# A mixture-of-experts block with attention on 8 cores: the repeated last row of the expert weights is made on the chip by matmuls instead of loaded

## The chip, the cores and the metric

The kernel runs on the 8 cores of one Trainium2 chip. Every core computes one half of the rows of one of the 4 batches, and no core waits for another. The metric is the device time of the slowest core in microseconds (us), as the median of several executions of the whole kernel.

## The reference, cut to what matters

The input `x` is 4 batches of 1024 rows of 128 numbers. Three steps follow each other, each added to its own input: a feed-forward layer of 8 experts, a causal attention, and the same feed-forward layer again.

```python
x = x + 0.5 * ffn(layernorm(x))
x = x + attn(layernorm(x))          # causal, 128 wide, with its own layer norm behind it
x = x + 0.5 * ffn(layernorm(x))

# ffn(x), for 8 experts:
gate_logits = x @ Wg.T              # 8 numbers a row; the best two experts get softmax weights comb
for e in range(8):
    h = x @ W1[e].T + b1[e]         # 128 -> 512
    a, b = split(h)                 # 256 and 256
    out += ((a * sigmoid(b)) @ Wo.T + bo) * comb[..., e]
```

A layer norm without weights makes rows whose 128 values sum to zero. So the last value of a row is minus the sum of the other 127, and `x @ W1[e].T` is the sum over 127 values of `x[d] * (W1[e][:, d] - W1[e][:, 127])`. The kernel uses that: the 128th value of its rows is a constant 1, the 128th row of the weights holds the bias `b1`, and from each of the other 127 weight rows the last weight row is subtracted.

## The kernel before, in words

A core holds 8 tiles of 128 rows (`TILES`): 4 of its own and 4 of the other half of its batch, which it needs as keys. The first feed-forward layer runs over 8 tiles, the second over the 4 own ones, 12 "rows" in all. One product of one tile with one expert is a **beat**, and there are 96. The order of the first is (tile 0, expert 0), (1, 0), (0, 1), (1, 1), (0, 2), (1, 2), (0, 3), (1, 3), (2, 0), (0, 4) and so on: beats 0 to 5 need experts 0 to 2, beat 6 is the first with expert 3, beat 12 the first with expert 5.

A beat is three matmuls on TensorE, 128x512 each, since weights and rows are split in a high and a low part of a shorter format (lines 778 to 780): `w_h` by high rows, `w_l` by high rows, `w_h` by low rows. Then ScalarE takes the sigmoid of one half (`gate`, line 752) and VectorE multiplies it by the other (`gated`, lines 1115 and 1121). Four PSUM banks (`h`) hold results, so beat b waits for the `gated` of beat b - 4. GpSimd adds up the experts of a tile (lines 603 and 615).

The weights `w1` come by 8 transfers of one expert each, with two parts for each partition: the weights, and the last row, which is the same in all partitions. For each expert a **sub** subtracts the second part from the first (expert 0 on VectorE, line 978; experts 1 to 7 on GpSimd, line 584), a **wh** on ScalarE rounds the result (line 667), and a **wl** takes the rest (experts 0 to 4 on VectorE, line 953; 5 to 7 on GpSimd, line 590). A tile group's rows are prepared by `f_stat`, `f_mean` (VectorE, lines 988 and 993), `f_rs` (GpSimd, lines 564 and 566), `f_norm` (VectorE, line 997), `xT` (transposes on TensorE, line 788, then ScalarE line 662 and VectorE line 948) and `lg`, the router (TensorE lines 800 and 801, VectorE line 1028). Group 0 is tiles 0 and 1, group 1 is tiles 2 and 3, group 2 is tiles 4 to 7.

Every engine runs its queue in an order written out by hand. The tables `PE_STAGES`, `ACT_STAGES`, `DVE_STAGES` and `POOL_STAGES` say what an engine does after its part of a beat; stage -1 lies ahead of beat 0. Stage 13 of TensorE holds `M`, two short matmuls that need nothing but the parameters (line 825), so that their start marks when beat 13 is through. `BANK_USES` gives the order in which units use the four other PSUM banks; a unit waits until the one ahead of it in its bank has been read. TensorE begins with two matmuls on zeros (line 921) and puts six half as wide ones (`warm`, line 930) between its first steps.

Of the kernel before, what the change touches and what calls it, by code (L numbers as in the profile page):

```python
# [15 lines left out]
P = D = 128  # L28
# [39 lines left out]
RAW_BEATS = [(r, e) for r, e in BEATS if e < RAW_E[r] and (r < ROWS - 1 or e < LAST_DVE)]  # L68
SUB_DVE = [0]
SUB_POOL = [e for e in range(E) if e not in SUB_DVE]  # L70
LOW_POOL = [5, 6, 7]
LOW_DVE = [e for e in range(E) if e not in LOW_POOL]

# [41 lines left out]
def qv_parts(a):  # L115
# [23 lines left out]
PE_STAGES = {  # L139
# [44 lines left out]
ACT_STAGES = {  # L184
    -1: "wgh, wh 0, xT 0, wh 1, wh 2, sig 0",
    2: "wh 3",
    3: "xT 1",
    5: "wh 4",
    6: "wh 5",
    7: "wh 6",  # L190
    8: "wh 7, raw 0 0",
    9: "raw 1 0",
# [56 lines left out]
DVE_STAGES = {  # L249
    -1: "f_stat 0, wg_sub, f_mean 0, sub 0, wgl, f_norm 0, wl 0, xT 0, wl 1, lg 0, top 0, f_stat 1, below 0, f_mean 1, wl 2",  # L250
    0: "places 0",
    1: "f_norm 1, choose 0, w0 0",
    2: "wl 3",
    3: "w1 0, xT 1, w2 0",
    4: "w3 0",
    5: "w4 0, wl 4",
    6: "w5 0",
# [66 lines left out]
POOL_STAGES = {  # L324
    -1: "f_rs 0, sub 1, sub 2, sub 3, f_rs 1, sub 4, sub 5, sub 6, sub 7, wl 5, wl 6, f_rs 2, wl 7",
    7: "sums 2",
# [35 lines left out]
}  # L362
# [46 lines left out]
def build_program():  # L409
    nc = bass.Bass("TRN2", target_bir_lowering=False)  # L410

    def dram(name, shape, kind="ExternalInput"):
        return nc.dram_tensor(name, shape, F32, kind=kind).ap()

    x_in = dram("x", [P, X_AT + TILES * D])
    w1_in = dram("w1", [P, E, 2, H2])
    params_in = dram("params", [P, PARAMS])
    out = dram("out", [P, SLOTS, D], kind="ExternalOutput")

    with ExitStack() as ctx:  # L420
# [3 lines left out]
        def sem(name):  # L424
# [57 lines left out]

        later = w1_raw.rearrange("p e n h -> p (e n h)")
        probs = later[:, 0:SLOTS * TILES * P].rearrange("p (j k) -> p j k", j=SLOTS)
# [24 lines left out]
        read_out = {n: sem(f"read_out_{n}") for n in BANK_USES}  # L509
        params_done, wg_sub, wg_high, wg_ready, w1_high, low_dve, low_pool = map(  # L510
            sem, "params_in wg_sub wg_high wg_ready w1_high low_dve low_pool".split())
        x_done = [sem(f"x_in{n}") for n in range(len(X_LOADS))]
        w1_done = [sem(f"w1_in{e}") for e in range(E)]
        setup_pool, ones_done, sub_dve, sub_pool = map(sem, "setup_pool ones_done sub_dve sub_pool".split())
        const_r, sq_scaled = map(sem, "const_r sq_scaled".split())
# [42 lines left out]
        @block.gpsimd
        def _(pool):
# [20 lines left out]

            def sub(e):

                pool.wait_ge(w1_done[e], 16)
                pool.tensor_tensor(w1_raw[:, e, 0, :], w1_raw[:, e, 0, :], w1_raw[:, e, 1, :], ALU.subtract)\  # L584
                    .then_inc(sub_pool, 1)
# [72 lines left out]
        def _(act):  # L658
# [107 lines left out]
        def _(pe):  # L766
# [161 lines left out]
            def keep_warm(n):  # L928
# [13 lines left out]
        def _(dve):  # L942
# [352 lines left out]
```

## Time and profile before

| | |
|---|---|
| time, median of 3 runs | 148.66 us (148.21 to 149.15) |
| span of the profiled execution, slowest core | 146.4 us |
| spans of the 8 cores | 143.5 to 146.4 us |
| TensorE busy with matmuls | 118.6 us (81%) |
| VectorE busy | 108.4 us (74%) |
| ScalarE busy | 86.4 us (59%) |
| GpSimd busy | 76.4 us (52%) |
| read from memory | 5.45 MB, all in the first 22 us |

The profile shows one execution. Its span runs from the first to the last instruction of a core. The page gives no time of its own for that execution; what lies around the span is taken as the difference to the median, 148.66 - 146.4 = 2.3 us. Busy shares are means over stages with different limits, so the stage that is changed has to be read by itself: it ends some 30 us into the span.

### The profile page before, as it was taken

The numbers are of one execution on the slowest core, as the hardware profiler recorded it, in microseconds if no ns is written. First come the engines' busy times: TensorE is split into PE (matmuls) and PEld (weight loads), VectorE is DVE, ScalarE is ACT, GpSimd is POOL, SyncE is SP. The second block draws the span as 40 slices with busy tenths as digits, with TensorE's granted clock in tenths as the row PEclk, the third lists the DMA queues.
The fourth block names the chain that finished last, engine by engine and source line by source line (L and its number), as shares of the span: only waits on it lengthen the run. The fifth ranks groups of instructions, "written<-read, shape, count | busy, mean of one in ns | idle before, by whom it ended". The sixth has DMA issues, their size and how long they took to land.

```text
span 146.4 us, 2901 instructions; the slowest of 8 cores (143.5 to 146.4 us)
## 1 busy us (share of the span) xinstructions
PE 118.6 (81%) x542; PEld 88.7 (61%) x542; DVE 108.4 (74%) x373; ACT 86.4 (59%) x225; POOL 76.4 (52%) x101
## 2 busy tenths in 40 slices
PE   5759839999696879998959598965996798979744
PEld 2258627886484448876728474843764686568443
DVE  0268997699799989978574696953895299998941
ACT  4033544787776444424959635399568987678420
POOL 3236872464189991579354446650222167867900
PEclk9999985799999999999999999999999999999968
DMA  4999970000000000000000000000000000000011
GB/s 84 197 302 323 318 265 1 2 4 0 0 4 0 0 0 0 7 2 0 0 0 0 4 0 0 0 2 0 4 2 0 2 0 2 0 4 4 0 36 36
DMA packets 2321, 5.89 MB, mean 40 GB/s; under 512 B 256, under 2 KB 1024, under 8 KB 2304
## 3 DMA queue, kind: packets, MB, share of 16 engines
q1 hardware_dynamic: 2304, 5.71, 13.5%
q8 instruction: 5, 0.08, 0.2%
q14 instruction: 12, 0.10, 0.2%
HBM read 5.45 MB, written 0.26 MB: 39 GB/s over the span
## 4 chain that ended last, share of the span: by engine, by line
PE 40%; issue 21%; DVE 17%; ACT 12%; DMA 5%; POOL 2%; DVEq 1%; SPq 1%; ACTq 0%; POOLq 0%
PE h L778 10%; PE h L779 8%; PE h L780 8%; DMA w_raw<-w 5%; ACT gate L752 5%; DVE gated L1121 3%; DVE w_l L953 2%; ACT L752 2%; PE bank_S L888 2%; PE bank_S L818 1%; DVE gated L1115 1%; ACT L745 1%; ACT w_raw L745 1%; DVE g_sum L1151 1%; DVE chosen L1058 1%
## 5 line engine op out<-in xcount | busy, mean ns | idle before, releaser
L778 PE MATMUL h<-w_h,xT_h 128*128 128x512 f32 x96 | 43.3, 451 | 6.4 <-DVE gated L1121 2.9
L752 ACT ACTIVATE gate<-h 128x256 f32<-128x256 f32 x96 | 35.4, 382 | 17.6 <-PE h L780 17.0
L615 POOL TENSOR_TENSOR gated<-gated 128x512 f32<-128x512 f32 x27 | 34.6, 1284 | 12.8 <-ACT gated L724 6.1
L779 PE MATMUL h<-w_l,xT_h 128*128 128x512 f32 x96 | 39.1, 407 | 0.0
L780 PE MATMUL h<-w_h,xT_l 128*128 128x512 f32 x96 | 38.9, 405 | 0.0
L1121 DVE SCALAR_TENSOR_TENSOR gated<-h,comb,gate 128x256 f32<-128x256 f32 x56 | 25.4, 471 | 6.2 <-ACT gate L752 5.9
L778 PEld LDWEIGHTS h<-w_h,xT_h 128*128 128x128 f32 x96 | 19.0, 198 | 12.5 <-issue 9.8
L780 PEld LDWEIGHTS h<-w_h,xT_l 128*128 128x128 f32 x96 | 18.8, 196 | 4.6
L779 PEld LDWEIGHTS h<-w_l,xT_h 128*128 128x128 f32 x96 | 18.9, 197 | 2.2
L1115 DVE TENSOR_TENSOR gated<-h,gate 128x256 f32<-128x256 f32 x40 | 16.1, 415 | 4.6 <-ACT gate L752 4.6
L724 ACT ACTIVATE gated<-gated,comb 128x256 f32<-128x256 f32 x34 | 16.5, 504 | 3.8 <-DVE comb_sum L1105 3.6
L584 POOL TENSOR_TENSOR w_raw<-w_raw 128x512 f32<-128x512 f32 x7 | 8.8, 1277 | 4.5 <-DMA w_raw<-w 4.5
L603 POOL TENSOR_TENSOR gated<-gated 128x1024 f32<-128x1024 f32 x3 | 7.3, 2426 | 6.1 <-ACT gated L724 5.9
L564 POOL TENSOR_TENSOR f_var_eps<-f_mean_var,ln_eps 128x1 f32<-128x1 f32 (+2 forms) x7 | 1.6, 234 | 13.1 <-DVE f_mean_var L993 13.1
L667 ACT ACTIVATE w_h<-w_raw 128x512 fp32r<-128x512 f32 x8 | 5.0, 626 | 5.4 <-DVE w_raw L978 3.4
L564 POOL TENSOR_TENSOR a_var_eps<-a_mean_var,ln_eps 128x2 f32<-128x2 f32 (+1 forms) x5 | 1.1, 223 | 13.0 <-DVE a_mean_var L993 13.0
L745 ACT ACT_TABLE_LOAD x5 | 6.4, 1283 | 1.3 <-DVE neg_max L1201 1.3
L988 DVE BATCH_NORM_STATS2 f_stats<-ident_x 128x6 f32<-128x128 f32 x12 | 3.0, 282 | 4.0 <-DMA ident_x<-x 3.9
L997 DVE TENSOR_SCALAR w_raw<-ident_x,a_mean_var,a_rstd 128x128 f32<-128x128 f32 x8 | 5.1, 672 | 1.0 <-POOL a_rstd L566 0.9
L953 DVE TENSOR_TENSOR w_l<-w_raw,w_h 128x512 fp32r<-128x512 f32 x5 | 4.9, 985 | 1.3 <-ACT w_h L667 1.3
L997 DVE TENSOR_SCALAR xn<-ident_x,f_mean_var,f_rstd 128x127 f32<-128x127 f32 x12 | 5.6, 499 | 0.3 <-POOL f_rstd L566 0.2
L590 POOL TENSOR_TENSOR w_l<-w_raw,w_h 128x512 fp32r<-128x512 f32 x3 | 3.9, 1289 | 3.5 <-ACT w_h L667 3.5
(200 smaller groups left out, 221.0 us busy)
## 6 DMA issues: line engine op xcount, KB each, us to landing
w_raw<-w SPq DMA_DIRECT2D x8, 512.0 KB, 10.2
params_rows<-params SPq DMA_DIRECT2D x1, 641.0 KB, 15.2
ident_x<-x SPq DMA_DIRECT2D x1, 256.0 KB, 13.6
out<-ident_x SPq DMA_DIRECT2D x4, 64.0 KB, 1.6
ident_x<-x SPq DMA_DIRECT2D x1, 200.0 KB, 2.8
ident_x<-x SPq DMA_DIRECT2D x1, 128.0 KB, 9.8
```

The source lines that it names most:

```text
L584: pool.tensor_tensor(w1_raw[:, e, 0, :], w1_raw[:, e, 0, :], w1_raw[:, e, 1, :], ALU.subtract)\
L615: ins = pool.tensor_tensor(g[:, 0:2, :], g[:, 0:2, :], g[:, e:e + 2, :], ALU.add)
L724: act.activation(gated[:, r % G_RING, e, :], gated[:, r % G_RING, e, :], ACT.Copy, scale=comb[:, r, e:e + 1])\
L745: act.activation(probs[:, j, 4 * c * P:4 * c * P + w], bank[BANK["sc", j, c]][:, 0:w], ACT.Exp, bias=neg_max[:, j:j + 1], accum_out=row_su ...
L752: act.activation(gate[:, b % RING, :], h_bank[b % RING][:, H:2 * H], ACT.Sigmoid).then_inc(gate_done, 1)
L778: pe.matmul(dst, a_h, b_h, start=True, stop=False)
L779: pe.matmul(dst, a_h, b_l, start=False, stop=False)
L780: return pe.matmul(dst, a_l, b_h, start=False, stop=True)
L953: dve.tensor_tensor(w1_l[:, e, :], w1_raw[:, e, 0, :], w1_h[:, e, :].bitcast(F32), ALU.subtract)\
L997: return dve.tensor_scalar(dst, src, mv[:, t, 0:1], rstd[:, t:t + 1], ALU.subtract, ALU.mult)
L1115: dve.tensor_tensor(gated[:, r % G_RING, e, :], h_bank[b % RING][:, 0:H], gate[:, b % RING, :], ALU.mult)\
L1121: dve.scalar_tensor_tensor(out=gated[:, r % G_RING, e, :], in0=h_bank[b % RING][:, 0:H], scalar=comb[:, r, e:e + 1], in1=gate[:, b % RING, :],
```

## The change

The second part of `w1` is no longer loaded. A transfer of 16 KB brings the last rows of all 8 experts into one partition. For each expert one matmul (**last e**, fp32, 128x512, with a contraction over that one partition) multiplies a row of 127 values -1 and one 0 by it, so that a PSUM bank holds minus the last row in 127 partitions. VectorE then adds the bank to the loaded weights. All 8 of these subs are VectorE's; wl 1 and wl 3 go from VectorE to GpSimd. The eight matmuls take banks S, U and G in turn. Six warm matmuls go. The orders of the engines in the first beats are rewritten; `f_stat 1` and `f_mean 1` stand behind beat 3 of VectorE instead of ahead of beat 0.

```diff
 PE_STAGES = {
-    -1: "warm 0, xT 0, warm 1, warm 2, warm 3, lg 0",
-    2: "warm 4, warm 5",
+    -1: "last 0, last 1, last 2, xT 0, last 3, last 4, last 5, lg 0, last 6",
+    1: "last 7",
     4: "xT 1",
 ACT_STAGES = {
-    -1: "wgh, wh 0, xT 0, wh 1, wh 2, sig 0",
-    2: "wh 3",
-    3: "xT 1",
-    5: "wh 4",
-    6: "wh 5",
-    7: "wh 6",
-    8: "wh 7, raw 0 0",
+    -1: "wgh, wh 0, xT 0, wh 1, wh 2, wh 3",
+    1: "wh 4, sig 0",
+    2: "wh 5",
+    3: "wh 6",
+    4: "wh 7",
+    5: "xT 1",
+    8: "raw 0 0",
 DVE_STAGES = {
-    -1: "f_stat 0, wg_sub, f_mean 0, sub 0, wgl, f_norm 0, wl 0, xT 0, wl 1, lg 0, top 0, f_stat 1, below 0, f_mean 1, wl 2",
-    0: "places 0",
-    1: "f_norm 1, choose 0, w0 0",
-    2: "wl 3",
-    3: "w1 0, xT 1, w2 0",
-    4: "w3 0",
-    5: "w4 0, wl 4",
+    -1: "f_stat 0, wg_sub, f_mean 0, sub 0, wgl, f_norm 0, sub 1, wl 0, xT 0, sub 2, lg 0, top 0, sub 3, wl 2",
+    0: "sub 4, below 0",
+    1: "sub 5, places 0",
+    2: "sub 6, wl 4",
+    3: "sub 7, f_stat 1, f_mean 1, choose 0, w0 0",
+    4: "f_norm 1, w1 0, w2 0",
+    5: "xT 1, w3 0, w4 0",
 POOL_STAGES = {
-    -1: "f_rs 0, sub 1, sub 2, sub 3, f_rs 1, sub 4, sub 5, sub 6, sub 7, wl 5, wl 6, f_rs 2, wl 7",
+    -1: "f_rs 0, wl 1, wl 3, f_rs 1, wl 5, wl 6, wl 7, f_rs 2",
 BANK_USES = {
-    "S": "xT 2, lg 2, ...
-    "U": "bw, ...
-    "G": "gT 5, ...
+    "S": "last 0, last 3, last 6, xT 2, lg 2, ...
+    "U": "last 1, last 4, last 7, bw, ...
+    "G": "last 2, last 5, gT 5, ...
...
             load_x(0)
+            sp.dma_start(last_rows, last_in).then_inc(last_done, 16)
             for e in range(E):
                 load_w1(e)
...
+            pool.memset(minus_ones[:, 0:P - 1], -1.0).then_inc(minus_done, 1)
+            pool.memset(minus_ones[:, P - 1:P], 0.0).then_inc(minus_done, 1)
...
+            def last_row(e):
+
+                pe.wait_ge(last_done, 16)
+                pe.wait_ge(minus_done, 2)
+                end(pe.matmul(begin("last", e)[:, :], minus_ones[:, :], last_rows[:, e, :], start=True, stop=True), "last", e)
...
             def sub(e):
 
+                unit = ("last", e)
                 dve.wait_ge(w1_done[e], 16)
-                dve.tensor_tensor(w1_raw[:, e, 0, :], w1_raw[:, e, 0, :], w1_raw[:, e, 1, :], ALU.subtract)\
-                    .then_inc(sub_dve, 1)
+                dve.wait_ge(written[BANK[unit]], USE[unit] + 1)
+                dve.tensor_tensor(w1_raw[:, e, :], bank[BANK[unit]][:, :], w1_raw[:, e, :], ALU.add)\
+                    .then_inc(read_out[BANK[unit]], 1)
```

## Rows read from the trace of the kernel before

**Rows 1.** Spans and mean granted TensorE clock, two of eight cores.

```profile
core 4: 146.4 us, clock 0.965
core 6: 143.5 us, clock 1.000
```

**Rows 2.** The chain that ended last, 1 to 40 us: start, us, what.

```profile
1.97 7.35 DMA w_raw<-w
```

**Rows 3.** Waits of TensorE, 0 to 50 us: total us, times, longest.

```profile
PE bank_T L788 <- DVE xn L997: 3.7, 2, 2.4
PE h L778 <- DVE w_l L953: 1.7, 1, 1.7
```

**Rows 4.** Timeline of TensorE, core 4: start, us, engine, line, operation.

```profile
1.80 3.75 PE L921 MATMUL h<-warm_rows 128*128 128x512 f32 x4 [1.80 <-POOL minus_half L647]
5.35 1.06 PE L930 MATMUL h<-warm_rows 128*128 128x256 f32 x2
8.84 0.66 PE L788 MATMUL bank_T<-ident_x,xn 128*128 128x128 f32 x2 [2.43 <-DVE xn L997]
...
12.56 0.77 PE L778 MATMUL h<-w_h,xT_h 128*128 128x512 f32 x1
...
19.24 0.48 PE L778 MATMUL h<-w_h,xT_h 128*128 128x512 f32 x1
...
21.90 0.77 PE L778 MATMUL h<-w_h,xT_h 128*128 128x512 f32 x1 [1.71 <-DVE w_l L953]
...
23.31 0.63 PE L778 MATMUL h<-w_h,xT_h 128*128 128x512 f32 x1
...
24.59 0.63 PE L778 MATMUL h<-w_h,xT_h 128*128 128x512 f32 x1
...
27.86 0.39 PE L778 MATMUL h<-w_h,xT_h 128*128 128x512 f32 x1
...
28.55 0.39 PE L778 MATMUL h<-w_h,xT_h 128*128 128x512 f32 x1
```

**Rows 5.** Timeline of TensorE, core 0, the first warm matmul.

```profile
5.23 0.59 PE L930 MATMUL h<-warm_rows 128*128 128x256 f32 x2
```

**Rows 6.** Timeline of VectorE, core 4.

```profile
4.52 0.25 DVE L993 BATCH_NORM_AGGREGATE f_mean_var<-f_stats 128x2 f32<-128x6 f32 x2
7.41 0.69 DVE L978 TENSOR_TENSOR w_raw<-w_raw 128x512 f32<-128x512 f32 x1 [2.64 <-DMA w_raw<-w]
...
8.09 0.59 DVE L997 TENSOR_SCALAR xn<-ident_x,f_mean_var,f_rstd 128x127 f32<-128x127 f32 x2
...
13.29 0.24 DVE L1034 MAX8 top<-logits 128x8 f32<-128x8 f32 x2
13.44 0.47 DVE L988 BATCH_NORM_STATS2 f_stats<-ident_x 128x6 f32<-128x128 f32 x2
...
15.28 0.41 DVE L1115 TENSOR_TENSOR gated<-h,gate 128x256 f32<-128x256 f32 x1
...
16.36 2.45 DVE L997 TENSOR_SCALAR xn<-ident_x,f_mean_var,f_rstd 128x127 f32<-128x127 f32 x2 [0.17 <-POOL f_rstd L566]
...
37.99 0.68 DVE L948 TENSOR_TENSOR xT_l<-bank_S,xT_h 128x512 fp32r<-128x512 f32 x1
```

**Rows 7.** Timeline of GpSimd, core 4.

```profile
5.25 0.71 POOL L566 TENSOR_TENSOR f_rstd<-f_var_eps,minus_half 128x2 f32<-128x2 f32 x1
...
16.23 4.97 POOL L584 TENSOR_TENSOR w_raw<-w_raw 128x512 f32<-128x512 f32 x4
```

**Rows 8.** The page's groups of ScalarE: busy, mean ns, idle before.

```profile
L752 ACT ACTIVATE gate<-h 128x256 f32<-128x256 f32 x96 | 35.4, 382 | 17.6 <-PE h L780 17.0
...
L667 ACT ACTIVATE w_h<-w_raw 128x512 fp32r<-128x512 f32 x8 | 5.0, 626 | 5.4 <-DVE w_raw L978 3.4
```

**Rows 9.** Timeline of TensorE, M behind beat 13, core 6.

```profile
28.18 0.38 PE L825 MATMUL bank_T<-params_rows 128*128 128x128 f32 x2
```

**Rows 10.** The same on core 4.

```profile
30.65 0.38 PE L825 MATMUL bank_T<-params_rows 128*128 128x128 f32 x2
```

More of the change, by code:

```diff
@@ L68 @@
 RAW_BEATS = [(r, e) for r, e in BEATS if e < RAW_E[r] and (r < ROWS - 1 or e < LAST_DVE)]
-SUB_DVE = [0]
-SUB_POOL = [e for e in range(E) if e not in SUB_DVE]
-LOW_POOL = [5, 6, 7]
+LOW_POOL = [1, 3, 5, 6, 7]
 LOW_DVE = [e for e in range(E) if e not in LOW_POOL]
@@ L415, in build_program @@
     x_in = dram("x", [P, X_AT + TILES * D])
-    w1_in = dram("w1", [P, E, 2, H2])
+    w1_in = dram("w1", [P, E, H2])
+    last_in = dram("w1_last", [1, E, H2])
     params_in = dram("params", [P, PARAMS])
@@ L441, in build_program @@
         expert_no = sb("expert_no", [P, 4, E])
-        w1_raw = sb("w1_raw", [P, E, 2, H2])
+        w1_both = sb("w1_both", [P, 2, E, H2])
+        w1_raw, last_rows = w1_both[:, 0], w1_both[0:1, 1]
+        minus_ones = sb("minus_ones", [1, P])
         w1_h = sb("w1_h", [P, E, H2], F32R)
@@ L481, in build_program @@
         a_rstd = sb("a_rstd", [P, TILES])
-        later = w1_raw.rearrange("p e n h -> p (e n h)")
+        later = w1_both.rearrange("p n e h -> p (n e h)")
         probs = later[:, 0:SLOTS * TILES * P].rearrange("p (j k) -> p j k", j=SLOTS)
@@ L509, in build_program @@
         read_out = {n: sem(f"read_out_{n}") for n in BANK_USES}
-        params_done, wg_sub, wg_high, wg_ready, w1_high, low_dve, low_pool = map(
-            sem, "params_in wg_sub wg_high wg_ready w1_high low_dve low_pool".split())
+        params_done, wg_sub, wg_high, wg_ready, w1_high, low_dve, low_pool, last_done = map(
+            sem, "params_in wg_sub wg_high wg_ready w1_high low_dve low_pool w1_last_in".split())
         x_done = [sem(f"x_in{n}") for n in range(len(X_LOADS))]
         w1_done = [sem(f"w1_in{e}") for e in range(E)]
-        setup_pool, ones_done, sub_dve, sub_pool = map(sem, "setup_pool ones_done sub_dve sub_pool".split())
+        setup_pool, ones_done, minus_done = map(sem, "setup_pool ones_done minus_done".split())
         const_r, sq_scaled = map(sem, "const_r sq_scaled".split())
@@ L542, in load_w1 @@
             def load_w1(e):
-                sp.dma_start(w1_raw[:, e, :, :], w1_in[:, e, :, :]).then_inc(w1_done[e], 16)
+                sp.dma_start(w1_raw[:, e, :], w1_in[:, e, :]).then_inc(w1_done[e], 16)
             load_x(0)
+            sp.dma_start(last_rows, last_in).then_inc(last_done, 16)
             for e in range(E):
@@ L579, in y_rstd_of @@
                 rstd(y_mv, y_var, y_rstd, j, j + 1, y_rs)
[L581 to L585, printed above, removed]
             def w_low(e):
                 pool.wait_ge(w1_high, e + 1)
-                pool.tensor_tensor(w1_l[:, e, :], w1_raw[:, e, 0, :], w1_h[:, e, :].bitcast(F32), ALU.subtract)\
+                pool.tensor_tensor(w1_l[:, e, :], w1_raw[:, e, :], w1_h[:, e, :].bitcast(F32), ALU.subtract)\
                     .then_inc(low_pool, 1)
@@ L651, in _ @@
             pool.wait_ge(setup_pool, 3)
-            stages = {"f_rs": f_rstd_of, "a_rs": a_rstd_of, "y_rs": y_rstd_of, "sub": sub, "wl": w_low, "sums": sums,
+            stages = {"f_rs": f_rstd_of, "a_rs": a_rstd_of, "y_rs": y_rstd_of, "wl": w_low, "sums": sums,
                       "tile_sums": tile_sums, "g_total": g_total, "resid": residual, "add_bfc": add_bfc}
@@ L664, in w_high @@
             def w_high(e):
-                act.wait_ge(sub_pool if e in SUB_POOL else sub_dve, (SUB_POOL if e in SUB_POOL else SUB_DVE).index(e) + 1)
-                act.activation(w1_h[:, e, :], w1_raw[:, e, 0, :], ACT.Copy).then_inc(w1_high, 1)
+                unit_read(act, "last", e)
+                act.activation(w1_h[:, e, :], w1_raw[:, e, :], ACT.Copy).then_inc(w1_high, 1)
             def router_high():
@@ L932, in _ @@
             pe.wait_ge(x_done[0], 16)
-            stages = {"xT": xT, "lg": router, "gT": gT, "dn": down, "M": wqk_of, "bw": beta_wfc,
+            stages = {"last": last_row, "xT": xT, "lg": router, "gT": gT, "dn": down, "M": wqk_of, "bw": beta_wfc,
                       "aT": aT, "qv": qv_of, "sc": scores, "pT": pT, "pv": pv, "yT": yT, "fc": fc, "warm": keep_warm,
@@ L952, in w_low @@
                 dve.wait_ge(w1_high, e + 1)
-                dve.tensor_tensor(w1_l[:, e, :], w1_raw[:, e, 0, :], w1_h[:, e, :].bitcast(F32), ALU.subtract)\
+                dve.tensor_tensor(w1_l[:, e, :], w1_raw[:, e, :], w1_h[:, e, :].bitcast(F32), ALU.subtract)\
                     .then_inc(low_dve, 1)
@@ L1269 @@
     w1_t = np.concatenate([w1.transpose(2, 0, 1)[:D - 1], np.asarray(L0_ffn_b1)[None]])
-    w1_last = np.concatenate([np.broadcast_to(w1[None, :, :, D - 1], (D - 1, E, H2)), zero])
     wg_t = np.concatenate([wg.T[:D - 1], zero[:, :, 0]])
     wg_last = np.concatenate([np.broadcast_to(wg[None, :, D - 1], (D - 1, E)), zero[:, :, 0]])
-    shared = {"w1": np.ascontiguousarray(np.stack([w1_t, w1_last], axis=2))}
+    shared = {"w1": np.ascontiguousarray(w1_t), "w1_last": np.ascontiguousarray(w1[None, :, :, D - 1])}
     weights = [np.asarray(L0_attn_Wq).T, np.asarray(L0_attn_Wk).T, np.asarray(L0_attn_Wv), np.asarray(L0_attn_Wfc),
```

6 rows, old and new, of the table BANK_USES are left out of this document.

## The prediction

> **What bounds the kernel now.** I read the cores first. Their spans run from 143.5 to 146.4 us, and core 4 sets the time [rows 1]. The change lies in the first 30 us, so the first question is whether time won or lost there reaches the end. The start of M answers it: on core 6 it is 28.18 us and the span 143.5, on core 4 it is 30.65 and 146.4 [rows 1, 9, 10]. From M to the end that is 115.3 and 115.8 us. A core that reaches M 2.5 us later ends 2.9 us later, so a shift before M is carried through nearly in full.
>
> Next, what sets M. The chain begins with the weights of expert 1, which land 7.35 us after their issue [rows 2], but that is only how it begins. TensorE's own timeline shows beat 0 at 12.56, beat 5 at 19.24, beat 6 at 21.90 [rows 4], and its waits show why: 3.7 us for `xn` (the transposes of tile groups 0 and 1) and 1.7 us for `w_l` of expert 3 [rows 3]. Between 15 and 22 us VectorE prepares weights and rows one after the other, and TensorE waits for it. From 27.86 on, beats follow at 0.69 us (28.55 less 27.86) [rows 4], TensorE's own pace. So until about 22 us the queue of VectorE is the bound, with what it waits for.
>
> Two things make that queue slow. Normalising tile group 1 took 2.45 us at 16.36, where group 0 took 0.59 at 8.09 [rows 6]: GpSimd ran four subs without a pause from 16.23 on, 1.24 us each [rows 7], and VectorE came between them. And TensorE's clock: beats step by 1.28 us (23.31 to 24.59) until about 27.8, then by 0.69 [rows 4], the two levels of 1.2 and 2.4 GHz. Beats 6 to 10 on core 4 are at the low one after the waits before them, 5.9 us from 21.90 to 27.86 [rows 4].
>
> **Traffic.** Each expert's transfer is halved, 2 of 5.45 MB go, and weights should land earlier: half of the data between 4 and 13 us. It is worth little. Sub 0 began at 7.41 on VectorE, when its data came [rows 6], and in the new order it must also wait for a matmul that ends at about 7.1. The later subs come after that at VectorE's pace, by which time I take the data to be there.
>
> **The eight matmuls.** The trace has no matmul over a single partition. The nearest rows are the warm matmuls on zeros, fp32 and 128x512: two of them take 1.80 to 5.35 us, 1.78 each at the low level [rows 4], and half of that, 0.89, at the high one. I bound one between nothing and 1.78 and take 1.78 for the first and 0.87 to 0.89 for the others. The nearest rows differ from it only in the depth of the contraction. The high level needs a reason: the old kernel let TensorE pause between 6.4 and 8.84 us, and core 4 was still low at 5.35 (1.06 for a 256-wide one), while core 0, without a pause yet, was high at 5.23 (0.59) [rows 4, 5]. The new queue has no pause until past 10 us.
>
> If time went with the depth of the contraction, these matmuls would be free, and the sum below would shrink by at most some 2 us, since VectorE's queue stays as it is.
>
> The Trainium skill (TensorE: Matmul & The Clock Gate, Why this matters for your kernels) measured that a matmul with a contraction of 32 takes the same time as one of 128. By that rule the price is that of the warm rows, though no row here shows it.
>
> **The subs.** One took 0.69 us from SBUF [rows 6]. From PSUM the nearest row is `xT_l`, 128x512, 0.68 us [rows 6]; I take 0.65 for a step in a row of them. Seven come to VectorE and two wl leave it, net +5 x 0.65 = 3.3 us of work, in just the stretch where it is the bound; all GpSimd subs (7 x 1.28) go. What VectorE gains is freedom from that collision, if GpSimd is idle at the right time.
>
> The Trainium skill (SBUF — State Buffer, Who interferes with whom) says that a VectorE instruction with at most one SBUF input stays out of GpSimd's way. The `gated` row of 0.41 with one PSUM input agrees [rows 6]; by that rule no new sub is slowed by GpSimd, and the sum has none slowed.
>
> **The new chain, core 4.** TensorE: last 0 ends 7.1, last 2 at 8.85, just when xT 0 stood before (8.84) [rows 4]. VectorE: sub 0 from 7.3 to 8.0, `xn` to 8.7, sub 1 9.35, wl 0 10.0, xT_l 10.4, sub 2 11.1. Now TensorE: last 5 shares bank G with last 2, so it waits for sub 2 and ends 12.1, and the router behind it 12.7. VectorE takes router and top two (0.5 us, 13.29 onwards in the old trace [rows 6]) and only then sub 3, at 14.2, for which last 6 waits in bank S: 15.2. Beat 0 starts at 15.2, not 12.56: +2.6.
>
> Then VectorE: beat 0 is through at 15.9 and its gate (0.38 [rows 8]) at 16.6; gated 0 17.0, sub 4 17.6, below 18.3, gated 1 18.7, sub 5 19.3, places 19.5. Meanwhile last 7 waits for sub 4 and holds beat 2 until 18.8; gate 2 is out at 20.1. Gated 2 20.5, sub 6 21.1, wl 4 21.8, gated 3 22.2, sub 7 22.8, `f_stat 1` (0.47 [rows 6]) and `f_mean 1` 23.6. GpSimd needs 1.2 us, as from the mean's end at 4.77 to the end of `f_rstd` at 5.96 [rows 6, 7]: 24.8. Before, gated 0 started at 15.28 and this `xn` could start at 16.36; now 24.9 [rows 6].
>
> What is queued behind `f_rs 1` on GpSimd is wl 5, 6 and 7, and ScalarE's wh (0.63 each [rows 8]) are ready for all three, so GpSimd again starts 1.3 us pieces back to back just as VectorE starts `xn`. That is the old collision, so I take 2.45 us for it again: xn ends 27.2, xT 1 27.4, beat 5 27.6, against 19.24. TensorE, which had beat 4 done by 21, has waited 6 us.
>
> **The sum.** Beat 5 comes 8.4 us later. The 1.7 us wait for `w_l` of expert 3 is gone, since wl 3 is done at 16. After so long a pause the low level starts with beat 5, not beat 6. So beat 5 costs 1.3, and the old stretch from 21.90 to M at 30.65, 8.75 us, is shortened by 0.6, as its low part begins one beat earlier: M at 27.6 + 1.3 + 8.75 - 0.6 = 37.1, that is +6.4. Carried on: 146.4 + 6.4 = 152.8 us of span, and with 2.3 around it **155.0 us** against 148.66.
>
> **Rivals.**
> 1. The collision at `f_norm 1` doesn't recur and the clock comes back sooner. Without it 2.45 becomes 0.6, -1.85; core 6 had no low stretch (M at 28.18 [rows 9]), so up to -2.5 more. 151 to 153 us. For it: start times of tenths of a microsecond decide it. Against: the order of the queues is the same as at 16.23.
> 2. The clock stays low over the eight matmuls, because the row of 16 KB lands late and leaves TensorE idle at 5.4, or because one-row matmuls don't raise it. Seven matmuls at 1.78 and not 0.88, of which two lie behind waits: +4 to +5.5, 159 to 160 us.
> 3. Faster: the VectorE queue is shorter than I count. What is on offer in the old kernel is 1.7 us for `w_l` 3, 1.85 of collision at `xn` and some 2.9 of low clock (half of 5.9), 6.4 in all [rows 3, 4, 6]. If `xn` of group 1 were ready before 19 us, these would come back less the 2.6 that beat 0 is late: some 3 us faster, 145.5. The point where it turns is `f_norm 1` ending at about 19; I have 27.2, since three more subs and a gated stand in front of it. Against it is the written order itself.
> 4. The weights land no earlier than before (expert 2 after 11 us). The chain waits a little at sub 1 and sub 2: +0.5 to +1, 155.5 to 156.
> 5. The later stages absorb part of the delay. VectorE and GpSimd collide elsewhere at other moments; 1 to 3 us, 152 to 154.
>
> **How the numbers follow.** The forecast with rival 4 has 0.55, the smaller losses (1 and 5) 0.22, rival 2 0.12, rival 3 0.06, and a result within 1% 0.05. The 1% is about what a measurement of this kernel tells from no change. The range goes from the low end of rival 1 to the high end of rival 2, 151.0 to 160.0; left out are the faster cases, the unchanged one and a few points of either tail. Slower by over 1%: 0.89; within 1%: 0.05; faster: 0.06.
>
> **What would show it.** In the new profile: last 0 to 2 at about 1.8, 0.9, 0.9 us; subs at 0.65 to 0.7; beat 0 near 15.2; `xn` of group 1 starting near 24.9, of 2.45 us; a TensorE wait of some 6 us ahead of xT 1; beat 5 near 27.6 and M near 37; from M to the end 115 us as before. It is wrong if VectorE reaches `f_stat 1` before 20 us, or if the rest after M is not 115.

## The result: 160.92 us, 8.1% slower

| | before | after |
|---|---|---|
| time, median | 148.71 us (148.21 to 149.15) | 160.92 us (160.79 to 160.94) |
| ratio after to before | | 1.081, 95% interval 1.078 to 1.0839 |
| spans of the 8 cores | 143.5 to 146.4 us | 154.2 to 159.4 us |
| TensorE, VectorE, ScalarE, GpSimd busy | 118.6, 108.4, 86.4, 76.4 us | 130.9, 107.5, 86.7, 70.0 us |
| read from memory | 5.45 MB | 3.37 MB |

The forecast was 155.0 with a range of 151.0 to 160.0: the sign was right, and the time lies 0.9 us above the range. VectorE and ScalarE are as busy as before. TensorE is busy for 12 us longer, which eight matmuls at the forecast price of about 8 us, less six warm ones, can't make. That is the first thing to read in this profile.

The cores of the kernel after, with span and granted clock (compare [rows 1]): this time core 2 is the slowest.

```profile
core 0: 154.2 us, clock 0.923
...
core 2: 159.4 us, clock 0.968
...
core 4: 155.8 us, clock 0.912
```

TensorE's timeline of the kernel after, core 2: start, duration, engine, line, operation.

```profile
1.96 3.75 PE L913 MATMUL h<-warm_rows 128*128 128x512 f32 x4 [1.96 <-POOL minus_half L633]
5.64 2.07 PE L772 MATMUL bank_S<-w_both,minus_ones 1*128 1x512 f32 x2
7.51 1.91 PE L772 MATMUL bank_U<-w_both,minus_ones 1*128 1x512 f32 x2
9.22 1.91 PE L772 MATMUL bank_G<-w_both,minus_ones 1*128 1x512 f32 x2
11.06 0.69 PE L780 MATMUL bank_T<-ident_x,xn 128*128 128x128 f32 x2
...
19.54 2.04 PE L772 MATMUL bank_S<-w_both,minus_ones 1*128 1x512 f32 x2 [1.43 <-DVE w_both L972]
21.51 0.80 PE L764 MATMUL h<-w_h,xT_h 128*128 128x512 f32 x1
22.11 0.63 PE L765 MATMUL h<-w_l,xT_h 128*128 128x512 f32 x1
...
24.91 2.04 PE L772 MATMUL bank_U<-w_both,minus_ones 1*128 1x512 f32 x2 [0.47 <-DVE w_both L972]
...
36.38 0.66 PE L780 MATMUL bank_T<-ident_x,xn 128*128 128x128 f32 x2 [5.46 <-DVE xn L991]
...
45.40 0.38 PE L817 MATMUL bank_T<-params_rows 128*128 128x128 f32 x2
```

One `last` is one row here (x2 are its two records). From last 1 to last 2 is 9.22 - 7.51 = 1.71 us, where I had taken 0.87 to 0.89. Every one of the eight is at the low level, and beat 0 too: its second matmul takes 0.63 us, not 0.39. (The first takes 0.80, but behind one of these fp32 matmuls it does so at either level, so the second is read throughout.) Beat 0 starts at 21.51 (forecast 15.2, before 12.56 [rows 4]), M at 45.40 (forecast 37.1, before 30.65 [rows 10]).

VectorE's timeline of the kernel after, core 2 (it answers to [rows 6]):

```profile
7.82 0.69 DVE L972 TENSOR_TENSOR w_both<-bank_S,w_both 128x512 f32<-128x512 f32 x1 [3.23 <-PE bank_S L772]
9.53 0.69 DVE L972 TENSOR_TENSOR w_both<-bank_U,w_both 128x512 f32<-128x512 f32 x1 [0.43 <-PE bank_U L772]
...
18.21 0.19 DVE L1022 TENSOR_REDUCE logits<-bank_T 128x16 f32<-128x32 f32 x1 [4.86 <-PE bank_T L793]
...
33.70 2.42 DVE L991 TENSOR_SCALAR xn<-ident_x,f_mean_var,f_rstd 128x127 f32<-128x127 f32 x2 [0.77 <-POOL f_rstd L556]
```

GpSimd's timeline of the kernel after, core 2 (it answers to [rows 7]):

```profile
33.56 3.71 POOL L574 TENSOR_TENSOR w_l<-w_both,w_h 128x512 fp32r<-128x512 f32 x3
```

Two things stand in these rows. VectorE, which I had as the bound, now waits for TensorE: 3.23 us for last 0 and 4.86 for the router. And the collision I forecast is there: GpSimd's three pieces start at 33.56, VectorE's normalisation between them takes 2.42 us, as 2.45 before. TensorE waits 5.46 us for it (forecast 6). On this core none of the waits of VectorE's subs is put down to a transfer; they name TensorE's banks. On cores 0, 5 and 7 the first sub does wait for its transfer (3.40 us on core 5), yet on 5 and 7 it starts at about 8.0, as good as here (7.82).

Core 4 of the same execution, TensorE's timeline:

```profile
7.00 1.02 PE L772 MATMUL bank_U<-w_both,minus_ones 1*128 1x512 f32 x2
7.85 1.02 PE L772 MATMUL bank_G<-w_both,minus_ones 1*128 1x512 f32 x2
...
10.39 1.91 PE L772 MATMUL bank_U<-w_both,minus_ones 1*128 1x512 f32 x2
...
16.38 2.04 PE L772 MATMUL bank_S<-w_both,minus_ones 1*128 1x512 f32 x2 [1.43 <-DVE w_both L972]
```

Here the level was high from about 7 us (0.85 from last 1 to last 2, as forecast) and low again from about 10, though TensorE had no pause in between. This core starts beat 0 3.1 us ahead of core 2 (18.36 against 21.51) and ends 3.6 us ahead of it (155.8 against 159.4).

### The profile page after: what moved, and what is told of

It is laid out like the page before. It is cut to its first block, busy times and chain, and to the rows that moved or that the text cites. A ratio compares the mean times of both kernels' runs of the same rounds, so it can differ in the third digit from the quotient of the medians.

```text
span 159.4 us, 2944 instructions; the slowest of 8 cores (154.2 to 159.4 us)
## 1 busy us (share of the span) xinstructions
PE 130.9 (82%) x546; PEld 91.3 (57%) x546; DVE 107.5 (67%) x378; ACT 86.7 (54%) x225; POOL 70.0 (44%) x98
## 3 DMA queue, kind: packets, MB, share of 16 engines
HBM read 3.37 MB, written 0.26 MB: 23 GB/s over the span
## 4 chain that ended last, share of the span: by engine, by line
PE 52%; issue 18%; DVE 15%; ACT 10%; POOL 2%; DVEq 1%; ACTq 0%; POOLq 0%
PE h L764 10%; PE h L766 9%; PE h L765 9%; ACT gate L738 4%; PE bank_S L772 4%; PE bank_U L772 3%; DVE gated L1115 3%; PE h L913 2%; PE bank_G L772 2%; DVE w_both L972 2%; ACT L738 1%; PE bank_S L880 1%; PE bank_S L810 1%; DVE g_sum L1145 1%; ACT L731 1%
## 5 line engine op out<-in xcount | busy, mean ns | idle before, releaser
L738 ACT ACTIVATE gate<-h 128x256 f32<-128x256 f32 x96 | 35.6, 384 | 28.3 <-PE h L766 27.7
L765 PE MATMUL h<-w_l,xT_h 128*128 128x512 f32 x96 | 39.8, 414 | 0.0
L766 PE MATMUL h<-w_h,xT_l 128*128 128x512 f32 x96 | 39.6, 413 | 0.0
L765 PEld LDWEIGHTS h<-w_l,xT_h 128*128 128x128 f32 x96 | 19.4, 202 | 2.5
L574 POOL TENSOR_TENSOR w_l<-w_both,w_h 128x512 fp32r<-128x512 f32 x5 | 6.2, 1265 | 13.2 <-ACT w_h L653 13.2
L653 ACT ACTIVATE w_h<-w_both 128x512 fp32r<-128x512 f32 x8 | 5.0, 629 | 10.5 <-DVE w_both L972 10.5
L772 PE MATMUL bank_S<-w_both,minus_ones 1*128 1x512 f32 x6 | 6.2, 1132 | 1.4 <-DVE w_both L972 1.4
L772 PE MATMUL bank_U<-w_both,minus_ones 1*128 1x512 f32 x6 | 5.9, 1078 | 0.5 <-DVE w_both L972 0.5
L780 PE MATMUL bank_T<-ident_x,xn 128*128 128x128 f32 x5 | 1.6, 407 | 5.5 <-DVE xn L991 5.5
L991 DVE TENSOR_SCALAR w_both<-ident_x,a_mean_var,a_rstd 128x128 f32<-128x128 f32 x8 | 5.2, 680 | 1.0 <-POOL a_rstd L556 0.9
```

Source lines behind the costliest of these rows:

```text
L738: act.activation(gate[:, b % RING, :], h_bank[b % RING][:, H:2 * H], ACT.Sigmoid).then_inc(gate_done, 1)
L772: end(pe.matmul(begin("last", e)[:, :], minus_ones[:, :], last_rows[:, e, :], start=True, stop=True), "last", e)
L991: return dve.tensor_scalar(dst, src, mv[:, t, 0:1], rstd[:, t:t + 1], ALU.subtract, ALU.mult)
```

## The experiments

All times are medians, ratios are to the kernel before on the same chip (148.3 to 148.4 us there). "M" is its start on the profiled core that ended last.

| experiment | time, us | ratio [95%] | M, us |
|---|---|---|---|
| e1 smaller transfers alone | 148.16 | 0.9964 [0.9925, 1.0003] | 28.99 |
| e2 after without its matmuls | 148.73 | 1.003 [0.9998, 1.0061] | 32.98 |
| e3 contraction over 128 | 153.32 | 1.031 [1.0252, 1.0369] | 38.18 |
| e4 warm matmuls between | 167.75 | 1.1302 [1.1265, 1.134] | 52.70 |
| e5 contraction over 8 | 161.44 | 1.0892 [1.0854, 1.093] | 45.90 |
| e6 contraction over 64 | 159.19 | none | 43.44 |
| e7 two short matmuls each | 152.39 | 1.0264 [1.0217, 1.0311] | 35.74 |
| e8 e7, xT 1 later | 153.91 | 1.0381 [1.0297, 1.0465] | 36.59 |
| e9 e7 with a fourth bank | 149.34 | 1.0047 [1.0013, 1.008] | 31.51 |
| e10 e9, norm 1 early | 145.41 | 0.9783 [0.9739, 0.9827] | 28.09 |
| e11 e2, norm 1 early | 147.21 | 0.9926 [0.99, 0.9953] | 31.85 |
| e12 e10, contraction over 8 | 148.17 | 0.9992 [0.9967, 1.0016] | 32.55 |

**e1, the traffic alone.** The kernel before with transfers of 256 KB; its subs subtract resident zeros, so the last row is not subtracted.

```diff
-    sp.dma_start(w1_raw[:, e, :, :], w1_in[:, e, :, :])
+    sp.dma_start(w1_raw[:, e, 0, :], w1_in[:, e, :])
-    tensor_tensor(w1_raw[:, e, 0, :], w1_raw[:, e, 0, :], w1_raw[:, e, 1, :], ALU.subtract)
+    tensor_tensor(w1_raw[:, e, 0, :], w1_raw[:, e, 0, :], warm[:, :], ALU.subtract)
```

> The kernel before with each expert's transfer halved to 256 KB and nothing else: every sub subtracts a resident tile of zeros and not the expert's last row, so that part of the computation is left out. It asks what the smaller transfers are worth alone. Theory (VectorE's queue and not the transfers sets the first 22 us): the first beat comes 1 to 2 us earlier, beat 6 hardly, and the time stays within 1 us of before, 147.5 to 149. Rival (the transfers were the bound): 2 to 4 us faster, 145 to 147.

Measured 148.16 us, inside the theory's range. The ratio is 0.9964, whose interval just takes in 1: earlier weights are worth 0.4%, 0.75% at most.

**e2, everything but the matmuls.** The orders of the kernel after; the warm matmuls are back, and the eight subs, all on VectorE, add zeros from SBUF (the last row is not subtracted).

```diff
-    -1: "last 0, last 1, last 2, xT 0, last 3, last 4, last 5, lg 0, last 6",
-    1: "last 7",
+    -1: "warm 0, xT 0, warm 1, warm 2, warm 3, lg 0",
+    2: "warm 4, warm 5",
...
-    dve.tensor_tensor(w1_raw[:, e, :], bank[BANK[unit]][:, :], w1_raw[:, e, :], ALU.add)
+    dve.tensor_tensor(w1_raw[:, e, :], warm[:, :], w1_raw[:, e, :], ALU.add)
```

> The changed kernel with its engine orders kept, but without the eight matmuls and their bank waits: the six warm matmuls stand where they stood before, and all eight subs on VectorE add a resident tile of zeros, so the last row isn't subtracted. It gives the price of the order and of VectorE's extra work by themselves. Theory (two causes, about equal: VectorE's order with the late norm of tile group 1, and the low clock in the one-row matmuls): 152 to 154. Rival A (the matmuls are the whole loss): 148 to 150. Rival B (the order is the whole loss): 158 to 161.

VectorE's timeline of e2, core 4:

```profile
13.88 1.25 DVE L969 TENSOR_TENSOR w_both<-warm_rows,w_both 128x512 f32<-128x512 f32 x1
```

The theory is refuted, and rival A's range (148 to 150) holds the 148.73 us. The new orders and seven more subs on VectorE show at M, 2.3 us after that of before (32.98 against 30.65), yet in the time they are 0.3% (0.4% against e1, which has the same smaller transfers). Where the 2.3 go is told below. One of these subs took 1.25 us beside a `wl` of GpSimd; in the kernel after no sub, from PSUM, is over 0.69 on any core.

**e3, the same matmuls with a contraction over 128 partitions.** The eight rows lie in partitions 0 to 7 of a tile of zeros, and a column of the identity, repeated 127 times, picks one. Everything else is the kernel after.

```diff
-    pe.matmul(bank, minus_ones[:, :], last_rows[:, e, :])
+    pe.matmul(bank[0:P - 1, :], ident[:, e:e + 1].to_broadcast([P, P - 1]), last_rows[:, :])
```

> The changed kernel with the same eight fp32 matmuls in the same places, but each contracts over all 128 partitions: the last rows lie in partitions 0 to 7 of a tile of zeros, and the stationary operand is a column of the identity repeated 127 times. Output and order are the same. Theory (a matmul over one partition doesn't hold TensorE's clock high, one over 128 does): the high level from about 7 us on, matmuls of 0.87 us, beat 0 near 15.2, M near 37, time 154 to 156. Rival (depth doesn't matter; the level is low for another reason): beat 0 on most cores near 21.5 and 160 to 161.5.

TensorE's timeline of e3, core 1:

```profile
5.34 1.90 PE L770 MATMUL bank_S<-last_rows,ident_x 128*127 128x512 f32 x2
7.05 1.05 PE L770 MATMUL bank_U<-last_rows,ident_x 128*127 128x512 f32 x2
7.94 1.02 PE L770 MATMUL bank_G<-last_rows,ident_x 128*127 128x512 f32 x2
...
28.50 0.66 PE L778 MATMUL bank_T<-ident_x,xn 128*128 128x128 f32 x2 [6.45 <-DVE xn L990]
```

VectorE's timeline of e3, core 1:

```profile
25.83 2.42 DVE L990 TENSOR_SCALAR xn<-ident_x,f_mean_var,f_rstd 128x127 f32<-128x127 f32 x2 [0.77 <-POOL f_rstd L557]
```

The time, 153.32 us, lies 0.7 us below the theory's range and far from the rival's. Ahead of the router this is the kernel that the prediction describes: the first row 1.71 (5.34 to 7.05), the next 0.89 (7.05 to 7.94). It isn't high throughout: on four of the eight cores, this one among them, the second matmul of beat 0 takes 0.63, on the other four 0.39 or 0.40. With a contraction over 128 partitions the kernel is 7.6 us faster than with one over a single one (153.32 against 160.92), though it computes no more of use.

**e5 and e6, a contraction over 8 and over 64.** As e3, with `[0:8]` or `[0:64]` for the partitions of both operands.

> The 128-deep kernel (153.3 us) with one edit: the eight matmuls contract over the 8 partitions that hold the rows and not over all 128. Tiles, transfers, orders and columns are the same. Theory (the depth of the contraction decides whether these matmuls hold TensorE's clock high): most cores stay at the low level until the experts' beats, beat 0 near 21, 160 to 162. Rival (it was another difference between the kernels: where the row lies, the repeated column as stationary operand, the wait of the transfer): 153 to 154.

> The same with 64 partitions, a step between. Theory (depth decides, more or less in proportion): somewhere between, 154 to 160, with the cores apart. Rival (any depth above a few rows is enough): 153 to 154. Either way the time of one matmul at one level should be that of the 128-deep one.

TensorE's timeline of e5, core 5:

```profile
5.49 2.07 PE L770 MATMUL bank_S<-last_rows,ident_x 8*127 8x512 f32 x2
7.36 1.91 PE L770 MATMUL bank_U<-last_rows,ident_x 8*127 8x512 f32 x2
```

TensorE's timeline of e6, core 2 and then core 7:

```profile
7.35 1.91 PE L770 MATMUL bank_U<-last_rows,ident_x 64*127 64x512 f32 x2
```

```profile
6.34 1.02 PE L770 MATMUL bank_U<-last_rows,ident_x 64*127 64x512 f32 x2
```

Over 8 it is the kernel after again, as the theory had it: 161.44 us, the second matmul of beat 0 at 0.63 on all cores, and beat 0 at 21.35 on three of them and some 18.2 on five. Since e5 has the stationary tile, the transfer and the subs of e3, none of these is the cause. Over 64 the cores part: beat 0 at 21.35 us on cores 0 to 3, and at 14.41 to 17.49 on the others. The spans of one execution differ by up to 6 us here, and which cores are ahead changes (in another execution core 4 alone, 153.6 us against 157.0 to 157.7), so e6 has no ratio; what counts are its rows.

**e4, warm matmuls between the one-row matmuls.** Six 256-wide warm matmuls of 128 partitions are put behind six of the eight.

```diff
-    -1: "last 0, last 1, last 2, xT 0, last 3, last 4, last 5, lg 0, last 6",
+    -1: "last 0, warm 0, last 1, warm 1, last 2, xT 0, warm 2, last 3, warm 3, last 4, warm 4, last 5, lg 0, warm 5, last 6",
```

> The changed kernel with its one-row matmuls kept and a warm matmul on zeros (128 deep, 256 wide) behind six of them. Theory (the one-row matmuls are what lets the clock down): the level comes up on more cores than before and the kernel is 2 to 4 us faster than the changed one in spite of 2.6 us more of TensorE work, 157 to 159. Rival (the level has another reason): the six matmuls are added at the low level, 0.85 each, about 5 us, 162 to 165.

TensorE's timeline of e4, core 3:

```profile
5.64 2.07 PE L772 MATMUL bank_S<-w_both,minus_ones 1*128 1x512 f32 x2
7.64 1.22 PE L922 MATMUL h<-warm_rows 128*128 128x256 f32 x2
8.80 2.07 PE L772 MATMUL bank_U<-w_both,minus_ones 1*128 1x512 f32 x2
...
28.75 0.63 PE L765 MATMUL h<-w_l,xT_h 128*128 128x512 f32 x1
```

Slower than theory (157 to 159) and rival (162 to 165) alike: both had priced a warm matmul too low. Each cost what it takes at the low level: 6.8 us for six, 1.14 each. Beat 0 is at the low level on all 8 cores (0.63). On cores 3 and 6 no row up to there is at the high one; on the other six the second row was (1.12 on core 0, at 7.40; in the kernel after only three cores had the high level for a while), but from 11 us on none. So deep matmuls in between, at this width, neither raised the level for good nor held it.

**e7, shorter matmuls.** From e3: the last rows are split once in a high and a low part of the shorter format, and an expert takes two matmuls of about 0.23 us (6.51 to 6.74 in e10 below), 0.46 in place of 0.89; three warm ones are back.

```diff
-    pe.matmul(to, of, last_rows[:, :], start=True, stop=True)
+    pe.matmul(to, of, last_h[:, :], start=True, stop=False)
+    pe.matmul(to, of, last_l[:, :], start=False, stop=True)
```

> The 128-deep kernel with the last rows split once into a high and a low part, so that each fp32 matmul (0.87 us at the high level) becomes two short ones in the format of the beats (0.23 each), and three warm matmuls to hold the clock. Theory (at the high level the matmuls cost their length, because each stands between VectorE's steps): the 4.6 us between the kernel without matmuls (148.7) and the 128-deep one (153.3) shrink to half or less, 149.5 to 151. Rival (the bank waits and the hops between engines cost it, not the length): 152 to 153.5.

Waits of TensorE in e7, core 6, up to 60 us (total, times, longest):

```profile
PE bank_T L790 <- DVE xn L1007: 7.0, 2, 6.4
...
PE bank_S L781 <- DVE w_both L988: 0.9, 1, 0.9
PE bank_G L781 <- DVE w_both L988: 0.9, 1, 0.9
PE bank_U L781 <- DVE w_both L988: 0.7, 1, 0.7
```

The rival's range (152 to 153.5) holds it. Halving the matmuls' time gave 0.9 us (153.32 to 152.39), and the intervals of the two ratios overlap, so even that isn't sure; the split itself adds an operation on ScalarE and one on VectorE. The waits say why it is so little: three of them wait for a sub to empty their bank, and xT 1 waits for VectorE as long as before.

**e8, xT 1 behind beat 7** on TensorE, ScalarE and VectorE, so that beats 5 to 7 don't stand behind it.

```diff
 PE_STAGES:  -    4: "xT 1"     +    7: "xT 1"
 ACT_STAGES: -    5: "xT 1"     +    7: "xT 1"
 DVE_STAGES: -    5: "xT 1, w3 0, w4 0"   +    5: "w3 0, w4 0"  ...  7: "xT 1, w6 0"
```

> The two-pass kernel with the transposes of tile group 1 behind beat 7 and not behind beat 4 on TensorE (ScalarE's and VectorE's parts likewise), since beat 8 is the first that needs them. Theory (TensorE stands still some 7 us in front of them with beats 5 to 7 ready): 2 to 4 us faster than the two-pass kernel, 146.5 to 148.5. Rival (VectorE's queue is full up to there anyway, and beats done earlier wait for it): within 1 us of the two-pass kernel.

VectorE's timeline of e8, core 7:

```profile
23.93 2.42 DVE L1007 TENSOR_SCALAR xn<-ident_x,f_mean_var,f_rstd 128x127 f32<-128x127 f32 x2 [0.77 <-POOL f_rstd L559]
...
29.31 0.42 DVE L951 TENSOR_TENSOR xT_l<-bank_T,xT_h 128x256 fp32r<-128x256 f32 x1
```

Both expectations were wrong: it made the kernel slower, by 1.5 us in the medians, though the two profiled executions (153.09 and 152.75) are only 0.3 us apart. TensorE does beats 5 to 7 sooner, but VectorE's chain is hardly moved: `xn` starts at 23.93 against 24.61 in e7 and `xT_l` at 29.31 against 30.15, each on the core that ended last. The wait of TensorE was only where VectorE's delay showed. Now TensorE waits 4.22 us ahead of the transposes and 2.86 behind them, beats 8 and 9 then go at the low level, and M comes at 36.59 and not 35.74.

**e9, a fourth bank.** From e7: last 3 uses the bank of `h` that beat 3 is the first to need, so the ring of lasts is S, U, G, V, and sub 4 goes ahead of beat 0.

```diff
-    "S": "last 0, last 3, last 6,   "U": "last 1, last 4, last 7,   "G": "last 2, last 5,
+    "S": "last 0, last 4, last 7,   "U": "last 1, last 5,   "V": "last 3",   "G": "last 2, last 6,
```

> The two-pass kernel (152.4 us) with a fourth bank for the spread rows (the last of the four that the beats use, free until beat 3), so that no matmul ahead of beat 0 waits for a sub of the same chain: last 3 takes the new bank, last 4 and 5 the banks of last 0 and 1, and the router no longer stands behind last 5's wait; sub 4 moves ahead of beat 0's product on VectorE. Theory (what is left of the matmuls' cost is the ring of three banks, which ties TensorE's queue to VectorE's): beat 0 comes near 12 and not 14.0, the time falls by 1.5 to 2.5 us, 150 to 151. Rival (what is left is the late first sub and the hops between engines, and VectorE's queue takes any gain back): within 0.7 us of 152.4.

VectorE's timeline of e9, core 6:

```profile
20.28 2.42 DVE L1011 TENSOR_SCALAR xn<-ident_x,f_mean_var,f_rstd 128x127 f32<-128x127 f32 x2 [0.77 <-POOL f_rstd L561]
```

Three microseconds (152.39 to 149.34), more than the 1.5 to 2.5 expected, from one more bank and the order that goes with it: last 5 and 6 no longer hold router and beat 0 until a sub is through. The collision at `xn` is still there, 4.3 us earlier than in e7 (24.61).

**e10, the norm of group 1 early.** From e9, VectorE's order only:

```diff
-    -1: "... top 0, sub 3, wl 2, sub 4",
-    0: "below 0",
-    1: "sub 5, places 0",
-    2: "sub 6, wl 4",
-    3: "sub 7, f_stat 1, f_mean 1, choose 0, w0 0",
-    4: "f_norm 1, w1 0, w2 0",
+    -1: "... top 0, sub 3, wl 2, f_stat 1, f_mean 1",
+    0: "below 0, sub 4",
+    1: "f_norm 1, places 0, sub 5",
+    2: "choose 0, w0 0, sub 6",
+    3: "wl 4, sub 7, w1 0",
+    4: "w2 0",
```

> The same with the norm of tile group 1 moved ahead on VectorE: its statistics ahead of beat 0, its normalising behind beat 1, where VectorE stood idle, and nothing of GpSimd behind it that could collide. Theory (the late norm is the second cost of the order): transposes of group 1 near 19 and not 27, the time 146.5 to 148.5, at or below the kernel before. Rival (in the kernel without matmuls the order cost next to nothing, so the late norm is taken back later): 149.5 to 151, as the four-bank kernel.

VectorE's timeline of e10, core 7, and below it TensorE's:

```profile
15.79 0.59 DVE L1011 TENSOR_SCALAR xn<-ident_x,f_mean_var,f_rstd 128x127 f32<-128x127 f32 x2
...
20.01 0.78 DVE L960 TENSOR_TENSOR w_l<-w_both,w_h 128x512 fp32r<-128x512 f32 x1
20.71 0.68 DVE L992 TENSOR_TENSOR w_both<-w_both,bank_S 127x512 f32<-127x512 f32 x1
```

```profile
6.51 0.40 PE L784 MATMUL bank_S<-last_l,pick 128*127 128x512 f32 x1
6.74 0.39 PE L783 MATMUL bank_U<-last_h,pick 128*127 128x512 f32 x1
...
15.68 0.47 PE L783 MATMUL bank_S<-last_h,pick 128*127 128x512 f32 x1 [2.50 <-DVE w_both L992]
```

145.41 us: 2.2% faster than the kernel before, with the whole of the change's computation, and faster than both kernels. `xn` starts at 15.79, in a stretch from 15.62 to 18.94 in which GpSimd is idle, and it takes 0.59 us. The theory's range began at 146.5, so the gain is larger than expected. What TensorE still waits for is 2.50 us for a bank, for last 7, and 1.0 us for `xT_l`.

**e11, the same early norm in e2**, without matmuls (the last row is not subtracted); **e12**, e10 with a contraction over 8.

```diff
-    pick[:, e:e + 1].to_broadcast([P, P - 1])
+    pick[0:E, e:e + 1].to_broadcast([E, P - 1])
-    pe.matmul(to, of, last_h[:, :], start=True, stop=False)
+    pe.matmul(to, of, last_h[0:E, :], start=True, stop=False)
```

> The kernel without matmuls (148.7 us, the last row not subtracted) with the same earlier norm. It tells whether the late norm costs anything by itself. Theory (it does, but behind the kernel's other limits): 1 to 3 us faster, 146 to 147.5. Rival (taken back by beat 24, as the 2 us between beat 13 and beat 24 were): 148 to 149.

> The best kernel so far (early norm, four banks, two short matmuls an expert, 145.4 us) with its matmuls contracting over the 8 partitions that hold the rows and not over 128. Theory (few-partition matmuls let TensorE's clock down wherever they fill its time): here they are short and stand between full-depth ones, so the low level lasts less long, but it is still seen in the first 16 us; 146.5 to 150. Rival (only long rows of such matmuls matter): within 0.7 us of 145.4.

VectorE's timeline of e11, core 0:

```profile
19.96 1.37 DVE L943 TENSOR_TENSOR w_l<-w_both,w_h 128x512 fp32r<-128x512 f32 x1
21.25 1.75 DVE L969 TENSOR_TENSOR w_both<-warm_rows,w_both 128x512 f32<-128x512 f32 x1
```

TensorE's timeline of e12, core 5:

```profile
7.34 0.63 PE L783 MATMUL bank_U<-last_h,pick 8*127 8x512 f32 x1
7.77 0.63 PE L784 MATMUL bank_U<-last_l,pick 8*127 8x512 f32 x1
...
16.20 0.63 PE L775 MATMUL h<-w_l,xT_h 128*128 128x512 f32 x1
```

Both times lie in the ranges of their theories. e11 is 1.8 us slower than e10, which does more. Its subs read SBUF alone, and `wl 4` and sub 7 take 1.37 and 1.75 us beside GpSimd, against 0.78 and 0.68 in e10. That this makes all of the 1.8 us isn't shown. e12 loses the gain of e10, 2.8 us, by the depth alone: steps of 0.43 (7.34 to 7.77) against 0.23, and beat 0 at the low level.

## Why the forecast was right in its sign and too low

**Where the 12.2 us come from.** Mean start over the 8 cores of some beats, from the timelines:

| | beat 0 | beat 18 | beat 24 | beat 95 |
|---|---|---|---|---|
| before | 11.5 | 33.4 | 40.1 | 134.7 |
| e1 | 10.2 | 32.0 | 38.7 | 134.6 |
| e2 | 10.1 | 35.6 | 40.7 | 134.9 |
| e3 | 14.4 | 39.9 | 45.0 | 139.6 |
| after | 20.5 | 47.3 | 52.4 | 146.6 |

At beat 24 the kernel after is 12.3 us late: 0.6 from order, subs and transfers (e2 less before), 4.3 from the eight matmuls at the high level and their banks (e3 less e2), 7.4 from the low level (after less e3). In the times it is 0.4 (148.73 less 148.33, the kernel before on that chip), 4.6 and 7.6. The split depends on what is taken away first: moving the norm ahead is worth 1.0% without the matmuls (e2 to e11) and 2.6% with them (e9 to e10), so part of the 4.6 may be the late norm, which costs more once the matmuls are there.

**Traffic and subs.** Right that the traffic is worth little (e1). The subs are 0.69 and 0.68 us (0.65 taken), none slowed by GpSimd, as forecast. The row I named for it was a poor one: the `gated` at 15.28 lies ahead of GpSimd's run of subs; the one at 20.09 lies in it and takes 0.36. And I worded it too widely: `xn` reads a single tile from SBUF and is stretched, so what the rows bear is that operations that read PSUM are not. I made VectorE's queue the main cost, and without the matmuls the queue costs 0.3% (e2).

**The step that failed: the price of the eight matmuls, rival 2 with its chance of 0.12.** I took the high level for all but the first, because the new queue gives TensorE no pause. The rows of core 4 and e3 against e5 show that this was no sufficient reason: without a pause, matmuls over 1 or 8 partitions left the level low or let it fall, and those over 128 had it high from the second on, up to the router. The Trainium skill (TensorE: Matmul & The Clock Gate, What's actually happening) says that the gate follows how busy TensorE has been; by that rule the level would have been high here, and the trace doesn't agree: TensorE was busy without a gap from 1.96 to 11.75 us in the rows of core 2, at 1.2 GHz. The rule that I had cited from the Trainium skill (TensorE: Matmul & The Clock Gate, Why this matters for your kernels), that a contraction over 32 takes as long as one over 128, agrees at equal level: over 1 partition a row takes 1.71 us at the low one, over 128 it is 1.71 too (e3, the first), and at the high one 0.85 and 0.89.

Rival 2 was also priced too low, at 4 to 5.5 us. It counted the eight matmuls alone; the router, xT 0 and beats 0 to 4 stood at the low level as well, and M came 7.2 us later (45.40 against 38.18 in e3).

**The new chain.** Where the level is nearly as assumed, e3, it held: `xn` at 25.83 (24.9 forecast) with 2.42 us (2.45), TensorE's wait 6.45 (6), xT 1 at 28.50 (27.4), M at 38.18 (37.1). So a mechanism that I had only worked out from the queues is there, 1 us later than I had it.

**The sum and what lies after M.** Two terms in it were too large. Around the span I took 2.3 us, from a median and a span of different executions; of the same execution it is 160.94 - 159.4 = 1.5. And from M to the end it is 159.4 - 45.4 = 114.0 us, not 115.75 (rival 5, in part). The balance: 155.0, + 8.3 at M, - 1.75 behind it, - 0.75 around it, gives 160.8. With the right level alone I'd have said about 162.

The 1.75 have a place. Between beats 18 and 24 before and e1 take 6.7 us, e2, e3 and after 5.1. In the kernel before, a small operation of VectorE started inside a double-width sum of GpSimd and ended only with it, and TensorE then waited for the `gated` behind it. Timelines of VectorE, GpSimd and TensorE of before, core 4:

```profile
35.09 2.17 DVE L1102 SCALAR_TENSOR_TENSOR comb<-exp_top,z_inv 128x16 f32<-128x16 f32 x1
```

```profile
34.86 2.37 POOL L603 TENSOR_TENSOR gated<-gated 128x1024 f32<-128x1024 f32 x1 [2.42 <-ACT gated L724]
```

```profile
37.82 0.47 PE L778 MATMUL h<-w_h,xT_h 128*128 128x512 f32 x1 [1.24 <-DVE gated L1115]
```

The same operation in the kernel after, core 2, VectorE:

```profile
49.27 0.17 DVE L1096 SCALAR_TENSOR_TENSOR comb<-exp_top,z_inv 128x16 f32<-128x16 f32 x1
```

It ends at 49.44, before GpSimd's sum begins there (49.59). In the kernel before, all eight cores have such an operation of over 2 us there; in the kernel after none. Each kernel whose mean I took that has the new orders takes 5.1 here, so it wins 1.6 us back, and that is where most of e2's 2.3 us at M went. That the collision is the cause rests on these rows and was not tried by itself. From beat 24 on the rest is 94.2 us (after), 94.6 (before, e3): carried in full, as forecast.

**Rivals 3 and 4.** Weights that come no earlier (4) played no part. The faster case (3) named its turning point, `f_norm 1` ending by about 19; e10 ends it at 16.4 and is 2.2% faster. The change as given ends it at 36.1.

**What stays open.** Why few-partition matmuls let the level down: the runs show that the depth decides, not how. Why some cores of one execution have the high level for a while (after, core 4) and others not, why four cores of e3 lose it for beat 0 though all wait as long ahead of it, and where between 64 and 128 partitions all would have it.

## What to carry to other kernels

A matmul's price and what it does to TensorE's clock are two questions: one that uses a few partitions takes the time of a full one, and in every kernel here it cost the matmuls around it their clock as well. Where such a matmul is wanted early, fill the contraction with zeros and give it enough PSUM banks that its reader's queue doesn't hold TensorE (splitting it in short-format parts came with these, but its own gain isn't shown); then ask for whom VectorE's new work makes the next stage late, and move that (here the norm of the next tiles) ahead. And take a delay through to the end only after looking for a collision on its way that it may miss.

## What the runs showed of the hardware

- One row over 1 or 8 partitions goes at 1.71 us (low level) on the slowest core although TensorE doesn't pause; over 128 it goes at about 0.9 from the second on, ahead of the router, and over 64 some cores do the one and some the other. The zeros in e3's tile, 120 of its 128 rows, didn't matter.
- The granted clock in the profile's records doesn't show this: from 0 to 20 us it reads 1.00 on core 2 of the kernel after, whose matmuls all go at the low level there, and 0.71 on core 0, which had the high level for a while. So core 2 with the slower start has the higher mean (0.968 against 0.923). In the first part the level has to be read from durations.
- A VectorE operation from SBUF to SBUF can be stretched beside GpSimd's pieces, two to four times: `xn` 2.42 us in e3, e8, e9 and after, against 0.59 in e10; a sub 1.25 and 1.75 against 0.69. The subs that read PSUM, 0.63 to 0.69, were slowed on no core of after and e10, though at least 8 and 32 of them ran beside a GpSimd piece.
